# Reordering the last two attention units and the last two batches on every engine, with the final sums on VectorE

**Trace summary.** One profiled execution on the slowest core, in us unless ns is written; L12 is line 12 of the kernel. 1 busy time (PEld: TensorE's weight loads), 2 busy tenths in 40 slices (PEclk: granted clock), 3 DMA queues, 4 the chain that ended last, 5 costly groups with the idle time before them and its releaser, 6 DMA issues.

```text
span 655.8 us, 18269 instructions
## 1 busy us (share of the span) xinstructions
PE 604.6 (92%) x7586; PEld 532.4 (81%) x7586; DVE 544.9 (83%) x1079; ACT 400.0 (61%) x631; POOL 311.3 (47%) x305
## 2 busy tenths in 40 slices
PE   4878999999999999999999999999999999997462
PEld 3566888888898989888888989898888889886451
DVE  4776899989898989899898989898998989796455
ACT  5675766666666766666666667666666666655040
POOL 1132445464545646464645456464646455363122
PEclk9788999999999999999999999999999999999776
DMA  8921301112030202121120302021211203020000
GB/s 294 333 71 41 89 30 50 50 38 78 14 103 3 86 29 64 52 53 63 39 78 13 102 4 84 30 62 54 53 64 37 79 14 102 3 85 28 1 17 32
DMA packets 35698, 41.33 MB, mean 63 GB/s; under 512 B 5792, under 2 KB 26272, under 8 KB 35616
## 3 DMA queue, kind: packets, MB, share of 16 engines
q1 hardware_dynamic: 35616, 40.16, 20.4%
HBM read 10.26 MB, written 4.19 MB: 22 GB/s over the span
## 4 chain that ended last, share of the span: by engine, by line
PE 84%; DVE 5%; ACT 3%; POOL 3%; issue 3%; DMA 1%; SPq 0%; ACTq 0%; POOLq 0%
PE ps L527 25%; PE ps L404 24%; PE ps L431 7%; PE ps L380 6%; PE ps L371 6%; PE ps L485 5%; PE ps L508 4%; PE ps L509 4%; ACT mag L677 1%; PE ps L555 1%; PE ps L361 1%; POOL Sm L1155 1%; DMA small<-in_L_attn_wv 1%; POOL PP L1169 1%; POOL small L1163 1%
## 5 line engine op out<-in xcount | busy, mean ns | idle before, releaser
L404 PE MATMUL ps<-xT,WqT 128*128 128x256 f16 x1536 | 183.8, 277 | 1.9 <-DVE WqT L975 1.4
L527 PE MATMUL ps<-WoT,pool 128*128 128x256 f16 x1536 | 180.8, 275 | 0.2 <-DVE pool L898 0.2
L404 PEld LDWEIGHTS ps<-xT,WqT 128*128 128x128 f16 x1536 | 149.5, 99 | 21.3 <-issue 1.5
L527 PEld LDWEIGHTS ps<-WoT,pool 128*128 128x128 f16 x1536 | 149.0, 99 | 17.3 <-DVE pool L898 0.3
L1163 POOL TENSOR_TENSOR small<-E,rr 128x576 f32<-128x576 f32 x63 | 72.7, 1153 | 102.2 <-DVE rr L883 102.2
L748 ACT ACTIVATE pool<-ps 128x512 f16<-128x512 f32 x126 | 68.4, 595 | 84.3 <-PE ps L509 84.3
L1169 POOL TENSOR_TENSOR PP<-small,PP 128x576 f16<-128x576 f32 x63 | 80.9, 1284 | 71.4 <-ACT PP L741 71.4
L708 ACT ACTIVATE Qs<-ps 128x576 f16<-128x576 f32 x128 | 82.6, 646 | 51.9 <-PE ps L404 51.9
L864 DVE TENSOR_TENSOR Qs<-ps,Qs 128x576 f16<-128x576 f32 x128 | 92.6, 724 | 6.9 <-ACT Qs L708 6.8
L1155 POOL TENSOR_TENSOR Sm<-Sm,mx 128x576 f32<-128x576 f32 x64 | 73.8, 1153 | 40.9 <-DVE mx L874 39.6
L898 DVE SCALAR_TENSOR_TENSOR pool<-ps,pool 128x512 f16<-128x512 f32 x128 | 81.9, 680 | 1.4 <-ACT pool L748 1.3
(11 more groups left out here) (111 smaller groups left out, 890.9 us busy)
## 6 DMA issues: line engine op xcount, KB each, us to landing
VW<-Vn SPq DMA_DIRECT2D x48, 120.0 KB
big<-Vn SPq DMA_DIRECT2D x48, 120.0 KB
X<-in_L_attn_x SPq DMA_DIRECT2D x16, 256.0 KB, 8.1
out<-pool SPq DMA_DIRECT2D x15, 256.0 KB, 2.3
VW<-Vn SPq DMA_DIRECT2D x48, 60.0 KB
big<-Vn SPq DMA_DIRECT2D x48, 60.0 KB
big<-in_L_attn_wq SPq DMA_DIRECT2D x4, 512.0 KB, 7.7
pool<-in_L_attn_wo SPq DMA_DIRECT2D x4, 512.0 KB, 9.1
```

The costliest lines, as they stand in the source:

```text
L404: a = pe.matmul(banks[BANK_Q[f]][:, j * 256:j * 256 + 256], WqT[:, k, wl, h * 128:h * 128 + 128], xT[:, b % 2, k, xl, :], start=(n == 1), ...
L527: a = pe.matmul(banks[BANK_OUT][:, t * 256:t * 256 + 256], OT[:, p, ol, h, t * 128:t * 128 + 128], WoT[:, 4 * g + h, wl, :], start=first, ...
```

**Timings so far.**

| what | us |
|---|---|
| median of 3 runs (658.22 to 659.28) | 658.97 |
| the profiled execution's own time | 657.54 |
| its span | 655.8 |
| TensorE matmul busy in the span | 604.6 (92%) |
| VectorE busy | 544.9 (83%) |
| ScalarE busy | 400.0 (61%) |
| GpSimd busy | 311.3 (47%) |

**Task.**

```python
x = L0_attn_x                                  # (16, 256, 256) float32
x = x + attn(layernorm(x), wq, wk, wv, wo)     # 16 heads of 128, 4 kv heads, causal,
                                               # 4 sink keys and a window of 32
x = x + ffn(layernorm(x), weight, bias)
# attn: softmax(mask(q k^T / sqrt(128))) v, then @ wo.T
# ffn:  x_scale = max|x| / 127 per row, x_q = round(x / x_scale); w_q likewise per output
#       y = (x_q @ w_q.T) * x_scale * w_scale + bias
```

**Patch.** The end after step 61 gets another order on all five engines. On GpSimd, unit 62's `p_norm` and unit 63's `s_shift` and unit 62's `p_low` stand ahead of batch 13's bias and residual sums (`ffn_store`). Batch 14's sums, and batch 15's bias sum, go from GpSimd to VectorE (`with_bias`, and the last sum in `ffn_out`). The feed-forward of batch 15 and the transposes of units 61 and 63 use `BANK_KV`; `fx` has two buffers. ScalarE takes over the high parts that VectorE made for unit 61. The output projection of unit 61 is one piece, and batch 14 is stored in two halves.

```diff
-        fx = sb("fx", [128, 8], F32)
+        fx = [sb("fx0", [128, 8], F32), sb("fx1", [128, 8], F32)]
+        def f_bank(b):
+            return BANK_KV if b == B - 1 else BANK_F
+        def pt_bank(u):
+            return {NU - 3: BANK_KV, NU - 1: BANK_KV}.get(u, BANK_PT)
...
 # SyncE
-            store(B - 2)
-            for t in range(2):
-                sp.wait_ge(f_z, t + 1)
-                sp.dma_start(out_v[B - 1][:, t, :], yo[:, (B - 1) % 2, t, :]).then_inc(out[(B - 1) % 2], 16)
+            for b in (B - 2, B - 1):
+                for t in range(2):
+                    sp.wait_ge(f_z, 2 * (b - B + 2) + t + 1)
+                    sp.dma_start(out_v[b][:, t, :], yo[:, b % 2, t, :]).then_inc(out[b % 2], 16)
...
 # TensorE, p_transpose(u)
-                if u < NU - 2:
-                    pe.wait_ge(s_m, u + 2 if u < NU - 3 else NU)
+                if u == NU - 3:
+                    pe.wait_ge(k_l, 2 * B)
+                elif u == NU - 1:
+                    pe.wait_ge(pt_ok, u - 1)
                 else:
-                    pe.wait_ge(pt_ok, u)
+                    pe.wait_ge(s_m, u + 2)
...
 # TensorE, the end, u = NU - 2
             scores(u)
+            pv(u - 2, 0)
+            pv(u - 2, 1)
             q_fill(u + 1, 0)
             q_fill(u + 1, 1)
-            pv(u - 2, 0)
-            pv(u - 2, 1)
+            p_transpose(u - 1)
             scores(u + 1)
-            p_transpose(u - 1)
             out_proj(u - 2)
             ffn_mm(B - 3)
             pv(u - 1, 0)
             pv(u - 1, 1)
             p_transpose(u)
-            out_proj(u - 1, 0, 2)
             pv(u, 0)
             pv(u, 1)
+            out_proj(u - 1)
             p_transpose(u + 1)
-            out_proj(u - 1, 2, 4)
             pv(u + 1, 0)
             pv(u + 1, 1)
             out_proj(u)
...
 # ScalarE, the end
+            p_high(u - 1)
+            o_high(u - 2, 0)
+            o_high(u - 2, 1)
             q_high(u + 1, 0)
-            for j in range(2):
-                o_high(u - 2, j)
-            p_high(u - 1)
             exps(u)
             q_high(u + 1, 1)
             pt_evac(u - 1)
+            p_high(u)
             exps(u + 1)
-            p_high(u)
+            o_high(u - 1, 0)
+            o_high(u - 1, 1)
             pt_evac(u)
             p_high(u + 1)
...
 # VectorE, new function and ffn_out(b)
+            def with_bias(b):
+                dve.wait_ge(ld_b, 16)
+                dve.wait_ge(f_x2, b + 1)
+                dve.wait_ge(out[b % 2], 16 * (b // 2))
+                dve.tensor_tensor(yo[:, b % 2], X[:, 2 * b:2 * b + 2, :], brow[:, :].unsqueeze(1).to_broadcast([128, 2, D]),
+                                  ALU.add).then_inc(f_xb, 1)
-                    if b == B - 1:
+                    if b >= B - 2:
                         dve.wait_ge(f_y, 2 * b + t + 1)
-                        dve.wait_ge(f_xb, 1)
                         dve.tensor_tensor(yo[:, b % 2, t, :], yo[:, b % 2, t, :], y[:, t, :], ALU.add).then_inc(f_z, 1)
...
 # VectorE, the end
             s_max(u)
+            o_low(u - 2, 0)
+            o_low(u - 2, 1)
             q_low(u + 1, 0)
+            q_low(u + 1, 1)
+            probs(u)
+            s_max(u + 1)
             ffn_residual(B - 2)
-            for j in range(2):
-                o_low(u - 2, j)
-            probs(u)
-            q_low(u + 1, 1)
             ffn_stats(B - 2)
-            s_max(u + 1)
-            for j in range(2):
-                o_high(u - 1, j)
-                o_low(u - 1, j)
-            ffn_out(B - 3)
             probs(u + 1)
...
+            o_low(u - 1, 0)
+            o_low(u - 1, 1)
             dve.wait_ge(p_h, NU)
             dve.tensor_tensor(PP[:, p, :, 1, :], Pn[:, p], PP[:, p, :, 0, :], ALU.subtract).then_inc(p_dve, 1)
+            ffn_out(B - 3)
+            o_low(u, 0)
+            o_low(u, 1)
             ffn_norm(B - 2)
-            for j in range(2):
-                o_low(u, j)
             ffn_quant(B - 2)
...
             ffn_residual(B - 1)
             ffn_stats(B - 1)
-            ffn_out(B - 2)
+            with_bias(B - 1)
             ffn_norm(B - 1)
             ffn_quant(B - 1)
+            with_bias(B - 2)
+            ffn_out(B - 2)
             ffn_out(B - 1)
...
 # GpSimd, the end
             p_low(NU - 3)
             s_shift(NU - 2)
+            p_norm(NU - 2)
+            s_shift(NU - 1)
+            p_low(NU - 2)
+            f_rstd(B - 2)
             ffn_store(B - 3)
-            f_rstd(B - 2)
-            s_shift(NU - 1)
-            p_norm(NU - 2)
-            p_low(NU - 2)
             f_rstd(B - 1)
-            add_bias(B - 1, X[:, 2 * B - 2:2 * B, :]).then_inc(f_xb, 1)
-            ffn_store(B - 2)
```

More of the change, by code:

```diff
@@ L169, in build @@
         s_m, s_mx, p_r = sem("s_m"), sem("s_mx"), sem("p_r")
-        pt_ok, o_l, o_h2 = sem("pt_ok"), sem("o_l"), sem("o_h2")
+        pt_ok, o_l = sem("pt_ok"), sem("o_l")
         f_x2, f_st, f_xn, f_s, f_xr, f_xq = (sem("f_x2"), sem("f_st"), sem("f_xn"), sem("f_s"),
@@ L243, in o_view @@
             return banks[BANK_O[j]][:, :].rearrange("p (h q) -> p h q", h=4), slice(128 * j, 128 * j + 128)
-        def o_h_at(u, j):
-            return 2 * (u - (u > NU - 3)) + j + 1
+        def f_bank(b):
+            return BANK_KV if b == B - 1 else BANK_F
+        def pt_bank(u):
+            return {NU - 3: BANK_KV, NU - 1: BANK_KV}.get(u, BANK_PT)
         def at(lag, t):
@@ L305, in _ @@
             store(B - 3)
-            store(B - 2)
-            for t in range(2):
-                sp.wait_ge(f_z, t + 1)
-                sp.dma_start(out_v[B - 1][:, t, :], yo[:, (B - 1) % 2, t, :]).then_inc(out[(B - 1) % 2], 16)
-            sp.wait_ge(out[0], 16 * (B // 2))
+            for b in (B - 2, B - 1):
+                for t in range(2):
+                    sp.wait_ge(f_z, 2 * (b - B + 2) + t + 1)
+                    sp.dma_start(out_v[b][:, t, :], yo[:, b % 2, t, :]).then_inc(out[b % 2], 16)
+            sp.wait_ge(out[0], 16 * (B // 2 + 1))
             sp.wait_ge(out[1], 16 * (B // 2 + 1))
@@ L477, in p_transpose @@
                 pe.wait_ge(p_l, u + 1) if u < NU - 1 else pe.wait_ge(p_dve, 2)
-                if u < NU - 2:
-                    pe.wait_ge(s_m, u + 2 if u < NU - 3 else NU)
-                else:
-                    pe.wait_ge(pt_ok, u)
-                v = half(BANK_PT, F16).rearrange("p (h q) -> p h q", h=4)
+                if u == NU - 3:
+                    pe.wait_ge(k_l, 2 * B)
+                elif u == NU - 1:
+                    pe.wait_ge(pt_ok, u - 1)
+                else:
+                    pe.wait_ge(s_m, u + 2)
+                v = half(pt_bank(u), F16).rearrange("p (h q) -> p h q", h=4)
                 for s in reversed(range(NT)):
@@ L510, in pv, with out_proj @@
                 a.then_inc(o_ps, 1)
-            def out_proj(u, h0=0, h1=4):
+            def out_proj(u):
                 b, g = divmod(u, KV)
                 p = u % 2
[L515 to L522, removed]
+                pe.wait_ge(o_l, 2 * u + 2)
+                if b == 0:
+                    pe.wait_ge(w_l, l_at(f"o{g}"))
+                if g == 0 and b:
+                    pe.wait_ge(f_x2, b)
+                for h in range(4):
                     for t in range(2):
@@ L529, in out_proj @@
                                           skip_group_check=True)
-                if h1 == 4:
-                    a.then_inc(out_ps, 1)
+                a.then_inc(out_ps, 1)
             def ffn_t(b):
                 pe.wait_ge(f_xq, b + 1)
-                if b == B - 1:
+                if b == B - 2:
                     pe.wait_ge(f_y, 2 * b)
-                else:
-                    pe.wait_ge(s_m, min(4 * b + 10, NU))
-                v = half(BANK_F, BF16)[:, 0:512].rearrange("p (k t) -> p k t", k=2)
+                elif b < B - 2:
+                    pe.wait_ge(s_m, 4 * b + 10)
+                v = half(f_bank(b), BF16)[:, 0:512].rearrange("p (k t) -> p k t", k=2)
                 for k in range(2):
@@ L550, in ffn_mm @@
                 if b < B - 2:
-                    pe.wait_ge(s_m, min(4 * b + 11, NU))
+                    pe.wait_ge(s_m, 4 * b + 11 if b < B - 3 else NU)
                 for t in range(2):
                     for k in range(2):
-                        a = pe.matmul(banks[BANK_F][:, t * 256:t * 256 + 256], xqT[:, k, t * 128:t * 128 + 128],
+                        a = pe.matmul(banks[f_bank(b)][:, t * 256:t * 256 + 256], xqT[:, k, t * 128:t * 128 + 128],
                                       WfT[:, k, :], start=(k == 0), stop=(k == 1))
@@ L723, in pt_evac @@
                 act.wait_ge(pt_ps, u + 1)
-                act.activation(PT[:, u % 2], half(BANK_PT, F16), ACT.Copy).then_inc(pt_ok, 1)
+                act.activation(PT[:, u % 2], half(pt_bank(u), F16), ACT.Copy).then_inc(pt_ok, 1)
             def ffn_t_evac(b):
@@ L729, in ffn_t_evac @@
                     act.wait_ge(fm_ps, b)
```

(51 more changed lines are left out.)

**Effect.** New time over old: 0.9769, so faster.

| | before | changed |
|---|---|---|
| median, us | 658.6 (657.3 to 659.28, 4 runs) | 642.7 (642.48 to 644.98, 4 runs) |
| ratio of the runs | | 0.9769 (95% interval 0.9741 to 0.9796) |
| profiled execution, us | 657.54 | 644.98 |
| its span, us | 655.8 | 643.2 |
| span from the start of unit 62's scores to the end, us | 58.3 | 41.8 |

The change made the kernel 15.9 us faster by the medians. The two traces differ by 12.6 us, because the stretch ahead of the end, which the change leaves alone, came out longer in the changed kernel's profiled execution: unit 62's scores begin at 597.52 us before and at 601.43 us after, and 3.4 us of that difference arose ahead of unit 0's scores (29.1 and 32.5 us).

A forecast was written before the change was run, and what follows sets the result against it. Chains between engines were taken to bind the end; batch 15's residual 14.0 us earlier and 2.0 us gained behind it gave 658.97 - 14.0 - 2.0 = 643.0, put at 643.5 us, range 639.5 to 648.5.

The forecast's parts named there:

- Where the end is bound: After step 61: no engine is full; chains between engines bind, with TensorE idle 6.42 us for VectorE and 11.07 for GpSimd.
- The new gaps: TensorE from unit 62's scores to the last projection: new waits of 1.0, 2.4, 1.2 and 1.1 us, 5.7 in all.
- The price of the clock: TensorE's matmuls up to the last projection: a lower granted clock behind the gaps costs about 2.5 us.
- The tail: Behind batch 15's residual: norm 1.9 us less, next small operation 0.3 less, bias sum filling a wait; together 2.0 us.
- The sum: Whole kernel: 658.97 less 14.0 up to batch 15's residual and 2.0 behind it gives 643.0, put at 643.5 us.
- The other side: Whole end: gaps hold the clock at 1.2 GHz, giving about 659 us, or 660 with another wait; chance of slower 0.03.

**Why the prediction was right, and the two terms that were mis-sized.**

The main cause of the 15.9 us is that TensorE waits far less for GpSimd and VectorE in the end. Between the start of unit 62's scores and batch 15's residual it stood 18.4 us before and 5.7 after, which is 12.7 of the 16.5 us that the end gained in the traces. Another 2.2 us are matmul time: the same 293 matmuls took 25.20 us before and 23.03 after, at a granted clock of 0.77 and 0.94. The last 1.6 us were gained behind that residual, mostly by the faster norm.

GpSimd's order took away the largest single wait, the 11.07 us, but neither that order nor the rest of the change carries the gain alone. With batch 13's sums put back ahead of both units' work on GpSimd (and batch 13's feed-forward output earlier on VectorE, as the sums need it), the kernel took 654.0 us, and its end was 10.5 us longer. With GpSimd's order alone added to the kernel before, it took 654.31 us (659.68 beside it), and its end was only 4.65 us shorter than before; the other reorderings without it gave 58.3 - 52.3 = 6.0. Together they give 16.5, which is 5.9 more than the sum of the two. The traces show where the 5.9 lie: 2.0 in the waits and 4.0 in the matmul time (-0.1 behind the residual). With GpSimd's order alone the waits fell by 6.0 us, because 5.1 us of new waits for VectorE came in place of the old one, and the matmuls took 1.4 us more (26.57), one projection 5.28 in place of 4.15. With everything but that order the waits fell by 4.8 and the matmuls took 0.5 more (25.66). Only together did both fall. Which of the other reorderings matters, on TensorE, ScalarE or VectorE, was not run by itself and is open.

**Where the end is bound.** The prediction said that chains between engines bind it. It named TensorE's waits of 6.42 us ahead of unit 63's scores and 11.07 us ahead of unit 62's transposes, and, as the cause of the second, GpSimd's wait of 14.87 us with batch 13's sums at the head of its queue. That held: the first fell to 1.03 us and the second to nothing.

**The new gaps.** It followed the new order by hand and put gaps of TensorE at 1.0 us ahead of unit 63's scores, 2.4 ahead of unit 60's projection, and 1.2 and 1.1 ahead of the last two products with V. The trace has 1.03, 2.39 and 2.3 for the last two together. This was the step that carried the forecast, and it came from ordinary durations of before: which instruction each engine meets next, and when its last input is there.

**The price of the clock, mis-sized.** It allowed 2.5 us for matmuls at the lower clock, put at that without a sum, from the granted 0.72 in the stretch with the wait of 6.42 us. It was 1.7: one projection of 24 matmuls took 4.45 us in place of 2.78 behind the gap of 2.39 us, and all the other matmuls up to the last projection ran at the full clock (granted 1.00 in the stretches before and after, 0.83 in that one). The levels are 1.2 and 2.4 GHz. The Trainium skill, "TensorE: Matmul & The Clock Gate", section "What's actually happening", has the same two levels and calls the lower one the default that activity releases; the windows here agree, as the granted clock was 0.58 in the ten microseconds of the kernel before with most of the wait of 11.07 us, and 0.91 in the next ten, with matmuls throughout. With batch 14's residual moved ahead of unit 62's row sums on VectorE, so that the gap did not arise, the projection took 2.78 us, all the matmuls up to batch 15's residual took 21.43 in place of 23.03, and the end became 2.8 us shorter. Batch 15's residual thus came 14.9 us earlier, where 14.0 were forecast.

**The tail, mis-sized.** From batch 15's residual to the end a gain of 2.0 us was forecast, from a faster norm without GpSimd's sums beside it, and 1.6 came. The norm did fall from 2.61 to 0.73 us, and the small operation behind it by 0.3. But that batch 15's bias sum fills a wait on VectorE at no cost was wrong: VectorE's sum of X and the bias ran while GpSimd took its first step to the reciprocal deviation, which took 0.59 us in place of 0.20, and the norm hangs on that. In the four traces with VectorE's sum at that place the step took 0.59 or 0.60 us, and in the two with the sums back on GpSimd 0.20. Batch 15's last outputs started 0.2 us behind the matmuls, as forecast, since batch 14's sums on VectorE ended there. With the sums back on GpSimd the norm took 2.61 us again and the end was 1.5 to 1.6 us longer, in two traces each; the medians (643.64 against 643.38 us) do not resolve it.

**The sum.** The two errors, 0.9 us too little and 0.4 too much, partly cancel, and that is luck: 16.0 us were worked out for the end and 16.5 came in the trace. That the whole time came within 0.8 us (643.5 against 642.7) is no finer test, as the unchanged stretch ahead of the end differed by 3.9 us between the two traces.

**The other side.** The rival was that the gaps hold the matmuls at half speed through the whole end, for about 659 us. It did not come: one of the four new gaps, the 2.39 us, was followed by the lower clock, and for one projection.

**What to carry to other kernels.**

Where each engine takes its work in order, look at what a wait stands in front of: batch 13's sums were not urgent, but GpSimd waited 14.87 us for their input with two units' urgent work behind them. The gain of two changes to one chain need not be the sum of the two: it was 4.65 and 6.0 us apart and 16.5 together. With either alone, waits remained or came in new places and the matmuls took 1.4 and 0.5 us more, so a trial of one alone can make the pair look small. A short gap of TensorE can cost more than its own length: 2.39 us of waiting brought 1.67 us of slower matmuls, and only half of the wait, but all of the clock's part, came back when it was removed.

**What the runs showed of the hardware.**

VectorE and GpSimd slow each other in both directions. Two norm instructions of 128x256 float32 took 0.73 us alone, 1.73 beside GpSimd's two sums of batch 13, and 2.61 beside its bias sums of batches 15 and 14. Within the pairs it was not an even slowing: of the pair at 1.73 us one instruction took 0.40, and the other, which began with GpSimd's second sum, 1.41, ending 0.16 us behind that sum; of the pair at 2.61 us each took 1.34, beside a sum of 1.26 to 1.31. A product of two float32 tiles of 128x576 took 0.76 us alone and 1.71 beside a GpSimd subtraction; and a 128x2 sum on GpSimd took 0.59 us in place of 0.20 when it began beside a float32 sum on VectorE, ending 0.05 us behind that. The Trainium skill, "Advanced Engine Details and Errata", section "VectorE Performance Modes", says that VectorE's second port is shared with GpSimd and that instructions which use both ports contend with GpSimd. The norm rows are in keeping with that, though no row shows which ports an instruction uses. The Trainium skill, "GPSIMD Engine Reference", section "Specifications", adds VectorE instructions with two inputs in SBUF, and the product's 0.76 against 1.71 us agrees with that.

The start of the program is the noisiest part: unit 0's scores began between 29.1 and 33.4 us in the eight traces, with loads that landed at different times. From there to unit 62's scores it was 566.5 to 569.3 us, while the end repeated to 0.1 us in the two kernels that were traced twice. For an effect of 1.5 us at the end, the trace from a fixed point on is the sharper measure.
